# A recurrent layer in two chains: wider state sums, a shifted copy on another engine, and larger output pieces

## The chip, the cores and the metric

The kernel runs on all 8 cores of one Trainium2 chip. Each core does the whole network for 2 of the 16 images; the cores do not talk to each other. The metric is device time in microseconds (us) of the slowest core, from one execution to the next the same program on the same data. Engines of a core: TensorE (PE in the profile: matmul, PEld: its weight loads), VectorE (DVE), ScalarE (ACT), GpSimd (POOL), SyncE (SP) and the DMA queues.

## The reference

Four layers run one after the other on x of shape (16, 32, 256, 256), fp32. Each adds its result to x after a group norm. Layers 0 to 2 are a binary 3x3 convolution, a spectral mixing of 16x16 modes, and a predicted depthwise 3x3 convolution. The change touches only layer 3, a recurrence along the skewed width:

```python
skewed[:, :, row, row + col] = x[:, :, row, col]          # row h is shifted right by h
i2s = einsum('oc,bchy->bohy', W2, skewed) + b2             # input part, first 256 columns
def step(carry, xt):                                       # 256 steps, one column each
    pc, ph = carry                                         # each (b, 32, 256 rows)
    s2s = W1_prev @ (ph shifted down by one row) + W1_cur @ ph + b1
    o, f, i = sigmoid of three quarters of (xt + s2s); gg = tanh of the fourth
    nc = f * pc + i * gg
    nh = o * tanh(nc)
out = x + hs                                               # hs: nh of all steps, (b, 32, 256, 256)
```

A row h sees no input before step h, so at step t the rows above t all hold the same state as one another.

## The kernel before

The first three layers run in `conv_phase`, `modes_phase` and `conv_phase` again, about 682 us in all. `lstm_phase` (from line 1005) is the recurrent layer; only it is changed.

**Layout.** The state `hid` has a ring of 8 step slots, each 257 columns wide, one column a row. Its lower 64 partitions (LOW: 2 images x 32 channels) hold the hidden state, its upper 64 (HIGH) the same state shifted by one row. So one matmul with the weight tile `wh` gives both recurrent terms. The image `img` holds rows 0 to 127 in LOW and rows 128 to 255 in HIGH; it is loaded in parts that end at the rows in `PARTS`, each part in two DMAs (one for each half), issued by SyncE one after the other. `chunk` holds the output, 32 columns of all rows, in two buffers.

**Live rows.** `rows(t)` is the number of rows computed at step t: 9 at first, 8 more every 8 steps, 256 at the end. Rows above are filled by copies of the last one.

**Chains.** While no more than `ALONE` rows are live there is one chain. After that (from step 40 in this kernel) the rows are cut at `border(t)`, and chain 0 (below the border) and chain 1 (above) go through the same work in turn, so that the engines can work on one while the other waits. The border is 29, 45, 61, 77, 93, 109 and 128 in the seven stretches of 32 steps from step 32 on. A chain's step is:

1. TensorE: two state sums (line 1154, k = 0 and 1, each 128 gates wide, with as many columns as the chain has rows). A matmul of fp32 shows as two passes in the trace, each with its own weight load, so a chain's state sums are four passes. Behind them it puts a share of the input sums of four steps later (line 1141, blocks of up to 32 rows by 4 steps, so up to 128 columns).
2. ScalarE: two gates (line 1176), the tanh of the sums.
3. VectorE: `fc` (line 1229), `ig` (1232), `cell` (1235), three products and sums.
4. ScalarE: tanh of the cell (line 1181).
5. VectorE: the hidden state into LOW, then into HIGH with the shift (line 1245); every eighth step also the copies for the new rows (1251, 1255).

Between 3 and 5 VectorE writes an output piece of the batch of four steps before (`output`, lines 1274 and 1277): 32 rows by 4 steps, always all eight pieces of a batch, live rows or not. For the first `EARLY` = 12 batches VectorE only halves the state (1274), and GpSimd adds the image (line 1307) once all of it is loaded. For later batches VectorE does both in one instruction (1277).

**What sets the order.** Every engine's instructions are written out by hand and each engine takes them in that order; semaphores (`hid_ready`, `sums_ready`, `gates_ready`, `cell_ready`, `tanh_ready`) hold them back. In each step ScalarE does gates, tanh of chain 0 and then gates, tanh of chain 1; TensorE does chain 0's sums and then chain 1's; VectorE chain 0 and then chain 1. SyncE stores each finished chunk of 32 columns.

## Time and profile before

| | us |
|---|---|
| median of 3 runs | 1563.92 (1562.82 to 1565.27) |
| the profiled execution | 1576.77 |
| its span, slowest core (7) | 1575.0 |
| spans of the eight cores | 1558.5 to 1575.0 |
| busy on that core: TensorE matmuls | 1228.0 (78%) |
| VectorE | 997.6 (63%) |
| weight loads | 872.2 (55%) |
| ScalarE | 543.2 (34%) |
| GpSimd | 115.8 (7%) |

Busy times are of one execution and of the slowest core. Matmuls are pipelined and their ends are modelled, so a busy TensorE is not one at its peak. The granted clock is a share of 2.4 GHz: 0.50 is 1.2 GHz. A wait in brackets behind a row is the time in which the engine had nothing to do before it, and what ended it.

### The profile page before, as it was taken

What the parts mean: (1) busy time and instruction counts of PE and PEld (TensorE: products, weight loads), DVE (VectorE), ACT (ScalarE), POOL (GpSimd) and SP (SyncE); (2) the same over time, 40 slices, a digit from 0 to 9 for tenths busy, and PEclk for the clock granted to TensorE, in tenths of its full rate; (3) what the DMA queues carried; (4) which work ended last, traced back from release to release, by engine and by line L of the source; (5) the groups of instructions that cost most, each with busy time, mean ns of one, the idle gap of its engine ahead of it and who ended that gap; (6) DMA issues with size and microseconds to landing.
All of it is one profiled execution on the core that took longest, in us unless ns stands there. A gap on an engine that the chain in (4) does not pass through costs nothing.

```text
span 1575.0 us, 18210 instructions; the slowest of 8 cores (1558.5 to 1575.0 us)
## 1 busy us (share of the span) xinstructions
PE 1228.0 (78%) x5832; PEld 872.2 (55%) x5832; DVE 997.6 (63%) x3600; ACT 543.2 (34%) x1712; POOL 115.8 (7%) x169
## 2 busy tenths in 40 slices
PE   0698999571979999924558999999999988876662
PEld 0232333151734443313447899889999987775552
DVE  4345221444736452223558899898898998998995
ACT  0121222314531412212224444444444444444442
POOL 0111110002421112100100000000000000000000
PEclk9987888675779999955555555555555566779995
DMA  9698695789944457669630030300300202202203
GB/s 196 159 258 237 174 324 148 198 201 154 190 110 122 121 134 195 169 128 198 115 51 3 1 54 1 54 1 1 54 1 15 41 1 27 28 1 26 29 1 54
DMA packets 250240, 156.45 MB, mean 99 GB/s; under 512 B 141888, under 2 KB 241792, under 8 KB 250112
## 3 DMA queue, kind: packets, MB, share of 16 engines
q1 hardware_dynamic: 230320, 119.62, 37.2%
q0 software_dynamic: 10368, 34.09, 8.0%
q10 hardware_dynamic: 9456, 1.57, 0.6%
q8 instruction: 47, 0.77, 0.2%
q14 instruction: 49, 0.40, 0.1%
HBM read 70.56 MB, written 50.59 MB: 77 GB/s over the span
## 4 chain that ended last, share of the span: by engine, by line
DVE 32%; PE 15%; ACT 3%; issue 3%; DMA 2%; SPq 0%; DVEq 0%
DVE hid_ls L1245 10%; PE sums_ls L1154 10%; DVE ig_ls L1232 5%; DVE cell_ls L1235 5%; DVE chunk_ls L1277 5%; PE sums_ls L1141 5%; DVE fc_ls L1229 4%; DMA img_ls<-x 2%; ACT tc_ls L1181 2%; DVE chunk_ls L1274 1%; ACT gate_ls L1176 1%; DVE hid_ls L1251 0%; DVE cell_ls L1255 0%; SPq L1099 0%; SPq L1095 0%
## 5 line engine op out<-in xcount | busy, mean ns | idle before, releaser
L1154 PE MATMUL sums_ls<-hid_ls,wh 128*128 128x128 f32 (+23 forms) x1888 | 466.0, 391 | 151.0 <-DVE hid_ls L1245 117.4
L1154 PEld LDWEIGHTS sums_ls<-hid_ls,wh 128*128 128x128 f32 x1888 | 402.3, 297 | 201.3 <-DVE hid_ls L1245 99.4
L352 PE MATMUL cps_l<-xb_l,wf_l 128*64 128x512 f32 x744 | 367.8, 654 | 0.0
L1141 PE MATMUL sums_ls<-img_ls,wx 128*128 128x128 f32 (+13 forms) x1360 | 348.4, 382 | 14.6 <-DMA img_ls<-x 14.6
L1176 ACT ACTIVATE gate_ls<-sums_ls,bias 128x128 f32<-128x128 f32 (+23 forms) x944 | 280.0, 313 | 119.6 <-PE sums_ls L1154 93.3
L1141 PEld LDWEIGHTS sums_ls<-img_ls,wx 128*128 128x128 f32 (+1 forms) x1360 | 295.4, 288 | 17.8 <-DMA img_ls<-x 8.2
L1181 ACT ACTIVATE tc_ls<-cell_ls 64x45 f32<-64x45 f32 (+11 forms) x472 | 124.9, 265 | 375.0 <-DVE cell_ls L1235 375.0
L1245 DVE SCALAR_TENSOR_TENSOR hid_ls<-gate_ls,tc_ls 64x128 f32<-64x128 f32 (+23 forms) x944 | 218.1, 231 | 22.9 <-ACT tc_ls L1181 1.1
L500 ACT ACTIVATE oc_l<-cps_l,nb_l 128x512 f32<-128x512 f32 x128 | 87.7, 687 | 340.1 <-PE cps_l L352 299.9
L350 PE MATMUL cps_l<-xa,wf_l 128*64 128x512 f32 x384 | 194.9, 661 | 3.3 <-issue 2.8
L672 DVE BATCH_NORM_STATS2 ost_l<-oc_l 128x6 f32<-128x512 f32 x128 | 81.8, 682 | 175.4 <-ACT oc_l L500 174.8
L350 PE MATMUL cps_l<-xa_l,wf_l 128*64 128x512 f32 x384 | 184.5, 646 | 0.0
L1277 DVE SCALAR_TENSOR_TENSOR chunk_ls<-hid_ls,img_ls 64x128 f32<-64x128 f32 (+7 forms) x466 | 154.6, 341 | 6.4
L1229 DVE SCALAR_TENSOR_TENSOR fc_ls<-gate_ls,cell_ls 64x45 f32<-64x45 f32 (+11 forms) x472 | 108.0, 229 | 78.4 <-ACT gate_ls L1176 65.7
L1232 DVE SCALAR_TENSOR_TENSOR ig_ls<-gate_ls 64x45 f32<-64x45 f32 (+11 forms) x472 | 109.8, 233 | 23.4 <-ACT gate_ls L1176 16.2
L350 PEld LDWEIGHTS cps_l<-xa_l,wf_l 128*64 128x64 f32 x384 | 55.7, 146 | 120.1 <-issue 119.9
L1235 DVE SCALAR_TENSOR_TENSOR cell_ls<-fc_ls,ig_ls 64x45 f32<-64x45 f32 (+11 forms) x472 | 108.2, 229 | 16.2
L350 PEld LDWEIGHTS cps_l<-xa,wf_l 128*64 128x64 f32 x384 | 54.2, 149 | 112.6 <-issue 110.9
L352 PEld LDWEIGHTS cps_l<-xb_l,wf_l 128*64 128x64 f32 x744 | 106.5, 148 | 0.0
L530 DVE BATCH_NORM_STATS2 ist_l<-xa_l 128x6 f32<-128x512 f32 x64 | 41.0, 682 | 37.3 <-DMA xa_l<-in_x_dram 37.3
L530 DVE BATCH_NORM_STATS2 ist_l<-xa 128x6 f32<-128x512 f32 x64 | 40.4, 683 | 32.5 <-DMA xa<-in_x_dram 22.5
L390 PE MATMUL yps_l<-ew,gs_l 128*128 128x256 f32 x192 | 52.5, 420 | 8.2 <-ACT gs_l L464 5.7
(155 smaller groups left out, 611.1 us busy)
## 6 DMA issues: line engine op xcount, KB each, us to landing
x<-oc_l SPq DMA_DIRECT2D x252, 128.0 KB, 4.2
xb_l<-xa POOLq DMA_DIRECT2D x64, 258.0 KB, 4.9
xb_l<-xa_l POOLq DMA_DIRECT2D x64, 258.0 KB, 4.8
out_dram<-chunk_ls SPq DMA_DIRECT2D x15, 1024.0 KB, 16.6
img_ls<-x SPq DMA_DIRECT2D x4, 2560.0 KB, 36.9
xa<-in_x_dram SPq DMA_DIRECT2D x32, 256.0 KB, 11.5
xa_l<-in_x_dram SPq DMA_DIRECT2D x32, 256.0 KB, 11.7
xa<-x SPq DMA_DIRECT2D x8, 1024.0 KB, 12.5
```

The source lines that it names most:

```text
L350: ins = nc.tensor.matmul(cps[0:2 * C, b], wf[u][:, dw], xa[u][:, k:k + GK, dw:dw + W], **f)
L352: ins = nc.tensor.matmul(cps[2 * C:P, b], wf[u][:, dw], copy_b[:, :, dw:dw + W], **f)
L500: nc.scalar.activation(oc[o][:, GK * g:GK * (g + 1)], cps[:, (2 * h + g) % 4], ACT.Identity, bias=nb[u][:, 0:1]).then_inc(evac, 1)
L1141: nc.tensor.matmul(sums[:, c, m % 2, k, a - r0:b - r0], tile(wx[half], k)[used], x, start=a == r0, stop=False, skip_group_check=True)
L1154: nc.tensor.matmul(sums[:, c, m % 2, k, 0:r1 - r0, tau], tile(wh, k), hid[:, (t - 1) % RING, r0:r1], start=False, stop=True, skip_group_ch ...
L1176: nc.scalar.activation(gate[k][:, r0:r1], sums[:, c, t // BATCH % 2, k, 0:r1 - r0, t % BATCH], ACT.Tanh, bias=bias[:, k:k + 1]).then_inc(g ...
L1181: nc.scalar.activation(tc[:, r0:r1], cell[:, r0:r1], ACT.Tanh, scale=0.5).then_inc(tanh_ready[c], 1)
L1229: v.scalar_tensor_tensor(out=fc[:, now], in0=gate[0][LOW, now], scalar=1.0, in1=cell[:, now], op0=ALU.add, op1=ALU.mult)
L1232: v.scalar_tensor_tensor(out=ig[:, now], in0=gate[0][HIGH, now], scalar=1.0, in1=gate[1][HIGH, now], op0=ALU.add, op1=ALU.mult).then_inc(p ...
L1235: v.scalar_tensor_tensor(out=cell[:, now], in0=fc[:, now], scalar=0.5, in1=ig[:, now], op0=ALU.mult, op1=ALU.add).then_inc(cell_ready[c], 1)
L1245: ins = v.scalar_tensor_tensor(out=h[of, r0 + shift:r1 + shift], in0=gate[1][LOW, now], scalar=1.0, in1=tc[:, now], op0=ALU.add, op1=ALU.mult)
L1277: ins = v.scalar_tensor_tensor(out=to, in0=of, scalar=0.5, in1=x, op0=ALU.mult, op1=ALU.add)
```

## The change

- The state sums of a single chain and of chain 1 now always stream 128 columns (`width`), whatever rows are live; chain 0's stay at the border's width. The extra columns go into parts of PSUM that nobody reads before they are written again.
- `ALONE` becomes 65: there is one chain up to step 63, two from step 64.
- From step 64 on VectorE writes the hidden state into LOW only. ScalarE copies it into HIGH with the shift (`shift`), chain 1's copy of the step before behind chain 0's two gates, chain 0's copy behind chain 1's two gates. TensorE's state sums wait for these copies (`shift_ready`): chain 0's for chain 0's, chain 1's for both.
- Outputs: GpSimd does nothing any more in the loop. VectorE writes only the live rows of a batch, in pieces of 64 rows by 4 steps that add the image at once, one to four pieces a batch (`pieces`). The rows that are not live in a chunk of 32 steps are written during the next 32 steps (`late`, `late_output`), 8 or 16 rows by 32 steps in one instruction, from two edge columns that ScalarE keeps for every batch (`edge`). In a single chain they come behind the hidden state; with two chains, outputs between chain 0's cell and its hidden state, late pieces between chain 1's.
- The image parts end at rows 9, 32, 64, 96, 128; input sums use all 128 partitions from the start and wait only for the rows that they read. A chunk is stored once its late pieces are there.

```diff
-ALONE = 48
 EPOCH = 32
+ALONE = 2 * EPOCH + 1
-PARTS = (0, 16, 48, 88, HALF)
+PARTS = (0, 9, 32, 64, 96, HALF)
-EARLY = 12
-ALL = 2 * EPOCH
+PIECE = 64
...
+        def pieces(m):
+            live = CW * (BATCH * m // CW + 1)
+            return [(half, a, min(a + PIECE, live - HALF * half, HALF))
+                    for half in range(2) for a in range(0, min(live - HALF * half, HALF), PIECE)]
+        def late(n):
+            live, r = CW * (n + 1), 16 if n == 0 else 8
+            two = [(slice(0, P), a, a + r) for a in range(live, HALF, r)]
+            return two + [(HIGH, a, a + r) for a in range(max(live - HALF, 0), min(live, HALF) if n < 4 else HALF, r)]
+        def late_at(t):
+            n, i = t // CW - 1, t % CW
+            if t // CW == 1:
+                i = t - CW - 8
+                i = i // 4 * 3 + i % 4 - 1 if i >= 0 and i % 4 else -1
+            return (n, late(n)[i]) if n >= 0 and 0 <= i < len(late(n)) else None
...
+        def width(c, t):
+            return border(t) if c == 0 and t >= first_of[1] else HALF
...
@@ SyncE
-                sp.wait_ge(added, min(batches, EARLY))
-                if batches > EARLY:
-                    sp.wait_ge(finished, batches - EARLY)
+                sp.wait_ge(finished, (n + 1) * CW // BATCH)
+                if late(n):
+                    sp.wait_ge(filled, last_late(n))
...
@@ TensorE
-                used = LOW if BATCH * m < ALL else slice(0, P)
-                while PARTS[parts_in.n] < (b if BATCH * m < ALL else HALF):
+                while PARTS[parts_in.n] < min(b, HALF):
...
                     pe.wait_ge(hid_ready[0], done(0, t))
-                    if t > first_of[1] and (c == 1 or grows(t)):
-                        pe.wait_ge(hid_ready[1], done(1, t) - 1)
+                    if t > first_of[1]:
+                        pe.wait_ge(shift_ready[0], done(1, t) - 1)
+                        if c == 1 or grows(t):
+                            pe.wait_ge(hid_ready[1], done(1, t) - 1)
+                            pe.wait_ge(shift_ready[1], done(1, t) - 1)
                     for k in range(2):
-                        nc.tensor.matmul(sums[:, c, m % 2, k, 0:r1 - r0, tau], tile(wh, k), hid[:, (t - 1) % RING, r0:r1],
+                        nc.tensor.matmul(sums[:, c, m % 2, k, 0:width(c, t), tau], tile(wh, k), hid[:, (t - 1) % RING, r0:r0 + width(c, t)],
...
@@ ScalarE
+            def shift(c, t, r0, r1):
+                if c == len(chains(t)) - 1 and t + 1 < STEPS:
+                    r1 = rows(t + 1)
+                act.wait_ge(hid_ready[c], done(c, t) + (c == 0))
+                nc.scalar.activation(hid[HIGH, t % RING, r0 + 1:r1 + 1], hid[LOW, t % RING, r0:r1], ACT.Copy).then_inc(shift_ready[c], 1)
...
                 gates(*now[0][:1], t, *now[0][1:])
+                if t > first_of[1] and not grows(t):
+                    shift(1, t - 1, *chains(t - 1)[1][1:])
                 cell_tanh(0, t, *now[0][1:])
+                if t % BATCH == 0 and 0 < t <= STEPS - CW:
...
+                    for of, at in ((LOW, rows(t0) - 1), (HIGH, rows(t0))):
+                        ins = nc.scalar.copy(edge[of, t0:t], hid[of, t0 % RING:t0 % RING + BATCH, at])
                 if len(now) == 2:
                     gates(1, t, *now[1][1:])
+                    shift(0, t, *now[0][1:])
                     cell_tanh(1, t, *now[1][1:])
+                    if t + 1 == STEPS or grows(t + 1):
+                        shift(1, t, *now[1][1:])
...
@@ VectorE
-                for of, shift in ((LOW, 0), (HIGH, 1)):
+                for of, shift in ((LOW, 0), (HIGH, 1))[:1 if t >= first_of[1] else 2]:
...
+            def late_output(n, piece):
...
+                h = edge[of, t0:t0 + CW].rearrange("p (a t) -> p a t", a=1).broadcast_to([lanes, b - a, CW])
+                v.scalar_tensor_tensor(out=chunk[of, n % 2, a:b], in0=h, scalar=0.5, in1=cells[of, a:b, PAD + t0:PAD + t0 + CW],
+                                       op0=ALU.mult, op1=ALU.add).then_inc(filled, 1)
...
+                for c, r0, r1 in now:
                     new_cell(c, t, r0, r1)
-                    if m:
-                        for i in ((2 * tau + c,) if len(chains(t)) == 2 else (2 * tau, 2 * tau + 1)):
-                            output(m - 1, i)
+                    if c == 0 and len(now) == 2 and m and tau < len(pieces(m - 1)):
+                        output(m - 1, tau)
+                    if c == 1 and late_at(t):
+                        late_output(*late_at(t))
                     new_hidden(c, t, r0, r1)
+                if len(now) == 1:
+                    if m and tau < len(pieces(m - 1)):
+                        output(m - 1, tau)
+                    if late_at(t):
+                        late_output(*late_at(t))
...
@@ GpSimd
-            for m in range(EARLY):
-                pl.wait_ge(halved, m + 1)
-                nc.gpsimd.tensor_tensor(to, to, cells[:, :, PAD + t0:PAD + t0 + BATCH], ALU.add).then_inc(added, 1)
```

## Rows read from the trace of the kernel before

**Rows 1.** The page, strip of 40 equal slices: the clock granted to TensorE, in tenths.

```profile
PEclk9987888675779999955555555555555566779995
```

**Rows 2.** Windows, core 7: stretch, length, busy us (instructions) by engine, clock, DMA, GB/s.

```profile
700.70:824.50 123.80, 61.80 (x224) 52.83 (x224) 61.44 (x297) 31.73 (x120) 11.15 (x9) 0.50 0.72 126
824.50:899.70 75.20, 66.48 (x254) 58.85 (x254) 61.46 (x305) 35.48 (x144) 3.75 (x3) 0.50 0.04 6
899.70:994.30 94.60, 90.94 (x382) 85.34 (x382) 85.10 (x406) 46.51 (x192) 0.00 (x0) 0.50 0.15 23
994.30:1095.00 100.70, 98.11 (x410) 90.64 (x410) 90.65 (x405) 49.42 (x192) 0.00 (x0) 0.50 0.14 22
1095.00:1203.20 108.20, 105.31 (x478) 102.90 (x478) 96.11 (x405) 52.60 (x192) 0.00 (x0) 0.50 0.13 20
1203.20:1316.10 112.90, 103.03 (x494) 99.08 (x493) 101.67 (x405) 51.43 (x192) 0.00 (x0) 0.58 0.12 19
1316.10:1434.40 118.30, 91.83 (x538) 86.12 (x538) 107.13 (x406) 52.11 (x192) 0.00 (x0) 0.79 0.18 19
1434.40:1554.66 120.26, 76.09 (x472) 64.15 (x470) 110.19 (x396) 51.05 (x190) 0.00 (x0) 0.90 0.17 18
```

**Rows 3.** Timeline, one chain of nine rows: start us, us, engine, line, out<-in xcount [idle].

```profile
706.24 0.93 PEld L1154 LDWEIGHTS sums_ls<-hid_ls,wh 128*128 128x128 f32 x4 [1.46 <-DVE hid_ls L1245]
706.24 1.02 PE L1154 MATMUL sums_ls<-hid_ls,wh 128*128 128x9 f32 x4 [1.37 <-DVE hid_ls L1245]
706.87 0.27 ACT L1176 ACTIVATE gate_ls<-sums_ls,bias 128x9 f32<-128x9 f32 x1 [1.05 <-PE sums_ls L1154]
707.29 0.27 ACT L1176 ACTIVATE gate_ls<-sums_ls,bias 128x9 f32<-128x9 f32 x1 [0.16 <-PE sums_ls L1154]
708.24 0.34 DVE L1245 SCALAR_TENSOR_TENSOR hid_ls<-gate_ls,tc_ls 64x9 f32<-64x9 f32 x2 [0.28 <-ACT tc_ls L1181]
708.63 0.60 PE L1154 MATMUL sums_ls<-hid_ls,wh 128*128 128x9 f32 x2 [0.80 <-DVE hid_ls L1245]
```

**Rows 4.** Timeline of TensorE: the first input sums, and those for step 8.

```profile
698.10 1.04 PE L1141 MATMUL sums_ls<-img_ls,wx 64*128 64x36 f32 x4 [6.45 <-DMA img_ls<-x]
720.30 0.69 PE L1141 MATMUL sums_ls<-img_ls,wx 64*128 64x68 f32 x2 [8.14 <-DMA img_ls<-x]
720.92 1.02 PE L1154 MATMUL sums_ls<-hid_ls,wh 128*128 128x9 f32 x4
```

**Rows 5.** Timeline, steps 25 and 26: a burst of GpSimd beside one chain.

```profile
772.86 6.13 POOL L1307 TENSOR_TENSOR chunk_ls<-chunk_ls,img_ls 128x512 f32<-128x512 f32 x5 [87.85 <-DMA img_ls<-x]
773.07 1.09 DVE L1229 SCALAR_TENSOR_TENSOR fc_ls<-gate_ls,cell_ls 64x33 f32<-64x33 f32 x1 [1.05 <-ACT gate_ls L1176]
779.46 1.06 PE L1154 MATMUL sums_ls<-hid_ls,wh 128*128 128x33 f32 x4 [5.81 <-DVE hid_ls L1245]
```

**Rows 6.** Timeline, the same step: state sums and gates of 33 rows.

```profile
772.08 1.06 PE L1154 MATMUL sums_ls<-hid_ls,wh 128*128 128x33 f32 x4 [0.86 <-DVE hid_ls L1245]
772.75 0.72 ACT L1176 ACTIVATE gate_ls<-sums_ls,bias 128x33 f32<-128x33 f32 x2 [1.22 <-PE sums_ls L1154]
```

**Rows 7.** Groups by shape: busy us, mean ns of one, idle before (stretches of steps 0, 64, 224).

```profile
L1245 DVE SCALAR_TENSOR_TENSOR hid_ls<-gate_ls,tc_ls 64x9 f32<-64x9 f32 x16 | 2.6, 160 | 1.3 <-ACT tc_ls L1181 1.1
...
L1181 ACT ACTIVATE tc_ls<-cell_ls 64x45 f32<-64x45 f32 x32 | 7.8, 242 | 21.6 <-DVE cell_ls L1235 21.6
...
L1245 DVE SCALAR_TENSOR_TENSOR hid_ls<-gate_ls,tc_ls 64x128 f32<-64x128 f32 x78 | 22.2, 285 | 2.5
L1277 DVE SCALAR_TENSOR_TENSOR chunk_ls<-hid_ls,img_ls 64x128 f32<-64x128 f32 x57 | 20.9, 367 | 0.8
L1277 DVE SCALAR_TENSOR_TENSOR chunk_ls<-hid_ls,img_ls 64x36 f32<-64x36 f32 x2 | 0.4, 210 | 0.1
```

**Rows 8.** Timeline near step 239 at full clock: weight loads, and two gates after a tanh.

```profile
1488.00 0.52 PEld L1154 LDWEIGHTS sums_ls<-hid_ls,wh 128*128 128x128 f32 x4 [0.90 <-DVE hid_ls L1245]
1489.08 0.60 ACT L1176 ACTIVATE gate_ls<-sums_ls,bias 128x128 f32<-128x128 f32 x2
```

More of the change, by code:

```diff
@@ L1080, in grows, with last_late @@
             return t > first_of[1] and border(t) > border(t - 1)
+        def pieces(m):
[12 more added lines that the diff above has]
+            return (n, late(n)[i]) if n >= 0 and 0 <= i < len(late(n)) else None
+        def last_late(n):
+            return sum(len(late(k)) for k in range(n + 1))
+        def width(c, t):
+            return border(t) if c == 0 and t >= first_of[1] else HALF
         both = (LOW, HIGH)
@@ L1265, in output @@
                 h = hid[both[half], t0 % RING:t0 % RING + BATCH].rearrange("p t r -> p r t")
-                if i == 0 and at == 0 and t0 >= 2 * CW:
-                    dve.wait_ge(stored[buf], 32 * (t0 // CW // 2))
+                if i == 0:
+                    c = len(chains(t0 + BATCH - 1)) - 1
+                    dve.wait_ge(hid_ready[c], done(c, t0 + BATCH - 1) + (c == 0))
+                    if at == 0 and t0 >= 2 * CW:
+                        dve.wait_ge(stored[buf], 32 * (t0 // CW // 2))
+                while PARTS[parts_in.n] < r1:
+                    dve.wait_ge(img_loaded[parts_in.n], 32)
+                    parts_in.next()
                 for a, b in ((r0, live), (live, r1)):
@@ L1278, in output @@
-                if i == 7:
-                    ins.then_inc(halved if m < EARLY else finished, 1)
+                    ins = v.scalar_tensor_tensor(out=chunk[both[half], buf, a:b, at:at + BATCH], in0=of, scalar=0.5,
+                                                 in1=cells[both[half], a:b, PAD + t0:PAD + t0 + BATCH], op0=ALU.mult, op1=ALU.add)
+                if i == len(pieces(m)) - 1:
+                    ins.then_inc(finished, 1)
+            def late_output(n, piece):
+                of, a, b = piece
+                lanes, t0 = of.stop - of.start, CW * n
+                dve.wait_ge(edge_kept, (n + 1) * CW // BATCH)
+                while parts_in.n < len(PARTS) - 1:
+                    dve.wait_ge(img_loaded[parts_in.n], 32)
+                    parts_in.next()
+                h = edge[of, t0:t0 + CW].rearrange("p (a t) -> p a t", a=1).broadcast_to([lanes, b - a, CW])
+                v.scalar_tensor_tensor(out=chunk[of, n % 2, a:b], in0=h, scalar=0.5, in1=cells[of, a:b, PAD + t0:PAD + t0 + CW],
+                                       op0=ALU.mult, op1=ALU.add).then_inc(filled, 1)
@@ L1291, in _ @@
                     new_hidden(c, t, r0, r1)
-            dve.wait_ge(hid_ready[1], done(1, STEPS - 1))
-            for i in range(8):
+                if len(now) == 1:
[3 more added lines that the diff above has]
+                        late_output(*late_at(t))
+            for c in range(2):
+                dve.wait_ge(shift_ready[c], done(1, STEPS - 1))
+            for i in range(len(pieces(STEPS // BATCH - 1))):
```

44 lines of the change are left out of this document (18 added, 26 removed).

## The prediction

> **What bounds the kernel now.** I read the strip of the page first, then busy times stage by stage over the recurrent layer, then single steps. The recurrent layer begins near 682 us and runs to the end. The strip [rows 1] shows TensorE's clock at half (1.2 GHz) through the middle of this layer and nearly full (2.4 GHz) only in its last fifth. The stages [rows 2] are cut where chain 0's cell tanh of steps 0, 40, 64, 96, 128, 160, 192 and 224 starts, and at the last tanh. Divided by their steps they give 3.10, 3.13, 2.96, 3.15, 3.38, 3.53, 3.70 and 3.76 us a step. From step 64 to 160 TensorE is busy 96% to 97% at 1.2 GHz and VectorE about 90%: both are near their limit. From 192 on VectorE is busy 91% and TensorE is not the limit. Up to step 40 no engine is full: one chain runs matmul, gate, cell, tanh, hidden in turn, 2.39 us a step at nine rows [rows 3].
>
> **The first forty steps: loading.** The first input sums start when 16 rows of both halves have landed, the sums for step 8 when 48 have, and there TensorE stands still 8.1 us [rows 4]. Between the two landings 32 rows of both halves took 22.2 us, 0.69 us a row. The new parts end at 9 and 32 rows: the first lands 7 x 0.69 = 4.9 us earlier, the second 16 x 0.69 = 11.1 us earlier, near 709.2. Work reaches that point near 708, so almost no stall is left. But VectorE now also waits there, for its first output, ahead of the next step's cell: the next state sums start near 711.2, where they started at 720.9 before. Gain 9.7 us.
>
> **GpSimd's adds go.** GpSimd does five adds in a burst at 772.9; VectorE's product beside it takes 1.09 us, where the same shape class takes 0.16 at nine rows [rows 5, 7]. The step around that burst took 7.4 us from one state sum to the next (772.08 to 779.46 [rows 5, 6]); the links of [rows 3] at 33 rows, an output and the hops give 2.7 or less: about 5 lost, and each of the seven later single adds stretches one VectorE instruction by about 1.1 us. Nothing in a single chain hides that. Nine of the twelve adds lie before step 40: 5.2 + 4 x 1.15 = 9.8 us gained. Bounds: 5 (only the burst) and 11.2 (every add's whole time).
>
> **Padding the single chain.** A state sum streams 9 to 41 columns before and 128 after. The gate starts 0.63 us after the sum's first pass at 9 columns [rows 3] and 0.67 at 33 [rows 6]: 1.67 ns a column. The second gate starts 0.42 us later. Padded, both start up to 119 x 1.67 = 0.20 us later, on the path. Outputs move from between cell and hidden (about 0.1 us exposed a step) to behind the hidden state, under more than 1 us in which VectorE waits for the gates. Net +0.05 us a step, +1.7 us over the other 34 steps; bounds 0 and +0.2 a step (7 us).
>
> **Steps 40 to 63 become one chain.** By the links of [rows 3] with 57 rows: hop 0.05, second gate start 1.25, gate and hop 0.32, product 0.24, cell 0.24, tanh and hop 0.29, two hidden writes 0.43, growth 0.06: 2.88 against 3.13 us. The late pieces (64 x 512 elements, about 0.7 us by the plain slope below) lie in the 1.2 us gap. Gain 24 x 0.24 = 5.8 us. All of the layer before step 64: 9.7 + 9.8 - 1.7 + 5.8 = 23.6 us gained.
>
> **From step 64: a ring through ScalarE.** This is the part that I weigh most. VectorE loses two hidden writes a step, and has fewer, larger outputs. But ScalarE's order becomes: both gates of chain 0, shift of chain 1 (step before), tanh 0, both gates of chain 1, shift of chain 0, tanh 1. Chain 1's state sums wait for its shift, which is queued behind chain 0's second gate; chain 0's next sums wait for the other shift, queued behind chain 1's second gate. So sum 0, gates 0, shift 1, sum 1, gates 1, shift 0, sum 0 form a closed ring, in which the chains no longer overlap on TensorE and ScalarE. Half of it at 45 rows and 1.2 GHz: second gate starts 1.05 + 36 x 1.67 ns = 1.11 us after the sum's first pass [rows 3, 6]; the next ScalarE instruction starts about 0.10 before the gate's end (two gates of 0.35 take 0.60 together [rows 8]), 0.19 later; the shift is taken as a tanh of that width, 0.24 [rows 7]; hop to TensorE 0.05, as from VectorE [rows 3]. Sum 1.59. The other half has 128 columns: 1.25 + 0.48 = 1.73. Ring 3.32 us, against 2.96. With the width it grows by 0.03 per half and epoch: 3.40 (was 3.15), 3.48 (3.38), and 3.60 for steps 160 to 183 with the odd long run of input sums between (was 3.45). Cost: 32 x 0.36 + 32 x 0.25 + 32 x 0.10 + 24 x 0.15 = 11.5 + 8 + 3.2 + 3.6 = 26.3 us. The shift is not shown before; its bounds are 0.16 (a nine-row VectorE write) and 0.29 (a gate at 33 rows, the second of the pair in [rows 6]), that is -0.16 to +0.10 us a step. Less VectorE work gives nothing here: its eight instructions of 0.2 us, its outputs and its stalls fit into 3.3 us.
>
> The Trainium skill ("TensorE: Matmul & The Clock Gate", section on the 16 sub-arrays, engine queue depths) says that TensorE can pull weight loads ahead while ScalarE's queue is strictly first in, first out. By the second half the ring stands, as I sum it. By the first half, a pull ahead of the wait would shorten it. In [rows 3] load and matmul start together after the wait, so the sum goes without it; it is the third rival.
>
> **When the clock is full.** Before, the stretch of steps 160 to 191 is the first with more than half clock (0.58), with state sums 93 wide and TensorE at its limit; 192 to 223 has 0.79. After, the sums of chain 1 are wider but the ring leaves gaps. I take these as nearly cancelling and put the rise at step 184. With full clock the passes follow 0.13 us apart [rows 8], the ring is about 2.8 us and VectorE decides. An output of 64x256: 64x128 takes 0.367 and 64x36 0.210 [rows 7], 1.7 ns an element, so 0.58 (bounds 0.37 and 0.73). Step at 128 and 117 rows: eight instructions 2.23, output 0.60 with its split, one uncovered tanh 0.37 (tanh 0.30 and two hops), hops and growth 0.24: 3.44. The same count with ten instructions and two outputs gives 3.79 for before, where 3.76 is measured. Steps 192 to 223: 2.08 + 0.56 + 0.38 + 0.24 = 3.26 against 3.70. Steps 184 to 191: 3.3 against 3.76 (the end of its stage is slower than its mean). Late fills (64x256 plain, about 0.42 by 0.160 at 9 and 0.285 at 128 elements [rows 7]) replace the second tanh stall. Gain: 8 x 0.46 + 32 x 0.44 + 32 x 0.34 = 3.7 + 14.1 + 10.9 = 28.7 us.
>
> **Sum.** -23.6 + 26.3 - 28.7 = -26.0, and the end (four outputs for eight, one more shift) 0. The profiled execution took 1576.8 us around a span of 1575.0, 12.9 above the median 1563.9; I carry the difference over to the median: 1538 us.
>
> **Rivals.** (1) Full clock from step 128, because the padding counts for more than the gaps. For it: TensorE was 97% busy there. Against: the ring idles it. VectorE then decides: 2.98 instead of 3.48 over 32 steps, 3.15 instead of 3.60 over 24: -27, 1511 us. (2) Slower: the ring holds and full clock is never held. Steps 184 to 255 then run on the ring at 3.65 to 3.78 instead of 3.3 to 3.44, 8 x 0.35 + 32 x 0.49 + 32 x 0.34 = 29 us: 1567; with shifts at a gate's 0.29 us, 0.1 a step over 192 steps, 1586. It is slower as soon as the ring stays above 3.7 us at 192. For it: the strip follows how full TensorE is. Against: before, 0.79 to 0.90 was granted at 3.7 us a step with narrower sums. (3) The weight loads are pulled ahead of the wait, 0.21 us per half, 0.43 x 120 steps = 52 us: 1486. (4) The early gains are half: 1550.
>
> **Chances.** Forecast 0.55 (its own range 1522 to 1554), rival 1 0.17, rival 2 0.12, rival 3 0.07, rival 4 0.09. Range 1500 to 1564: leaves out rival 3 and nearly all of rival 2. A difference of 0.2% (3 us) is what a measurement can tell from none. Slower: rival 2 less a little, 0.11. Same: 0.05. Faster: 0.84.
>
> **What would show it.** Steps of 3.3 us from 64 to 96, ScalarE's shift followed at once by state sums that had waited for it, TensorE idle before both chains' sums; the clock at half until about 184, then steady; VectorE below 80% in the middle; the first stall near 709 us; no GpSimd work beside VectorE. The prediction is wrong if the steps from 64 to 128 are no longer than 3.0 us, or the clock rises before step 160.

## The result: 0.85% slower, where 1.7% faster was forecast

The changed kernel takes 1577.9 us (median of 6 runs) against 1564.6 us for the kernel before in the same runs: a ratio of 1.0085, 95% interval 1.0055 to 1.0115. The forecast was 1538 us, its range 1500 to 1564. The kernel before was run again beside each group of experiments, with medians between 1562.6 and 1566.9 us; each ratio below is against the runs beside it. A few executions in which one die ran slower are left out of the ratios, though not of the medians.

The stages of the recurrent layer in the profile after (core 2, the slowest), cut at the same steps as [rows 2] (length, then busy us of TensorE, weight loads, VectorE, ScalarE, GpSimd with counts, clock, DMA share, GB/s):

```profile
681.50:791.10 109.60, 59.94 (x222) 50.40 (x222) 41.27 (x232) 34.31 (x139) 0.00 (x0) 0.50 0.77 134
791.10:860.80 69.70, 41.03 (x159) 35.63 (x160) 35.66 (x149) 22.55 (x84) 0.00 (x0) 0.50 0.19 31
860.80:981.10 120.30, 98.89 (x382) 85.91 (x382) 62.42 (x302) 70.95 (x273) 0.00 (x0) 0.50 0.12 18
981.10:1104.00 122.90, 105.74 (x410) 91.83 (x409) 68.64 (x303) 74.24 (x272) 0.00 (x0) 0.50 0.12 18
1104.00:1228.90 124.90, 115.93 (x479) 105.26 (x478) 76.23 (x310) 77.66 (x273) 0.00 (x0) 0.51 0.11 18
1228.90:1347.10 118.20, 101.69 (x494) 92.31 (x494) 80.38 (x307) 78.73 (x273) 0.00 (x0) 0.63 0.13 19
1347.10:1451.80 104.70, 76.91 (x538) 69.01 (x537) 84.59 (x310) 76.34 (x272) 0.00 (x0) 0.96 0.18 21
1451.80:1555.60 103.80, 70.96 (x472) 59.96 (x470) 86.71 (x300) 74.53 (x254) 0.00 (x0) 0.94 0.15 21
```

Divided by steps and set beside the forecast (difference of a stage from the kernel before, us):

| steps | before, us a step | after, us a step | forecast difference | measured difference |
|---|---|---|---|---|
| 0 to 39 | 3.10 | 2.74 | -17.8 with the first load | -14.2, and the first load about -4 |
| 40 to 63 | 3.13 | 2.91 | -5.8 | -5.5 |
| 64 to 95 | 2.96 | 3.76 | +11.5 | +25.7 |
| 96 to 127 | 3.15 | 3.84 | +8.0 | +22.2 |
| 128 to 159 | 3.38 | 3.90 | +3.2 | +16.7 |
| 160 to 191 | 3.53 | 3.69 | -0.1 | +5.3 (median of the cores +0.7) |
| 192 to 223 | 3.70 | 3.27 | -14.1 | -13.6 |
| 224 to 255 | 3.75 | 3.25 | -10.9 | -16.0 |

The profiled cores reach the recurrent layer at different times, so stages are compared and not spans. From the issue of the first load to the first tanh of a cell it is 16.8 us before and 12.7 after, in the median of the cores. (The last stage of [rows 2] ends with the last tanh and the one above where it starts; the table has both cut at its start.) The stages add up to about +21 us on this core, +16 in the median of the cores; less the 4 us of the first load that is +17 and +12, beside the +13.3 us of the runs. Only steps 160 to 191 differ much between the cores: 3.42 to 3.69 us a step, at 0.81 to 0.63 of the clock, and the profiled core is the extreme one.

VectorE fell from 90% busy to 52% in steps 64 to 95, TensorE from 96% to 82%, and the steps became longer all the same: the mark of a chain of waits. In steps 128 to 159 TensorE still reads 93% busy, so busy time alone does not tell there; e13 to e15 below do.

The chain itself, two chains' turn near step 68 (timeline: start us, us, engine, line, what, how many [idle before it, ended by]). L1182 are state sums, L1204 gates, L1212 the shifted copy:

```profile
877.04 0.93 PEld L1182 LDWEIGHTS sums_ls<-hid_ls,wh 128*128 128x128 f32 x4 [0.57 <-issue]
877.07 1.06 PE L1182 MATMUL sums_ls<-hid_ls,wh 128*128 128x45 f32 x4 [0.30 <-ACT hid_ls L1212]
...
877.39 0.18 DVE L1294 SCALAR_TENSOR_TENSOR hid_ls<-gate_ls,tc_ls 64x28 f32<-64x28 f32 x1
877.74 0.73 ACT L1204 ACTIVATE gate_ls<-sums_ls,bias 128x45 f32<-128x45 f32 x2 [0.38 <-PE sums_ls L1182]
...
878.49 0.23 ACT L1212 ACTIVATE hid_ls<-hid_ls 64x28 f32<-64x28 f32 x1
...
878.86 1.20 PE L1182 MATMUL sums_ls<-hid_ls,wh 128*128 128x128 f32 x4 [0.29 <-ACT hid_ls L1212]
...
879.66 0.71 ACT L1204 ACTIVATE gate_ls<-sums_ls,bias 128x28 f32<-128x28 f32 x2 [0.45 <-PE sums_ls L1182]
...
880.40 0.24 ACT L1212 ACTIVATE hid_ls<-hid_ls 64x45 f32<-64x45 f32 x1
...
880.78 1.05 PE L1182 MATMUL sums_ls<-hid_ls,wh 128*128 128x45 f32 x4 [0.49 <-ACT hid_ls L1212]
```

This is the ring of the prediction, link for link: chain 0's sums at 877.07, its gates, the copy of the other chain at 878.49, chain 1's sums at 878.86, its gates, the copy at 880.40, chain 0's sums at 880.78. Chain 1's hidden state was ready at 877.57, but its copy stood behind chain 0's two gates until 878.49. Only the ring's length is another: 1.79 + 1.92 = 3.71 us, where 1.59 + 1.73 = 3.32 was forecast. The gates start 0.67 and 0.80 us after the first pass, where 0.69 and 0.83 follow from [rows 3] and [rows 6]. What is longer is what comes behind them: the copy starts 0.02 to 0.03 us after the second gate's end and not 0.10 before it, and the sums start 0.14 us after the copy's end and not 0.05.

### The profile page after: what moved, and what is told of

Its sections match the earlier page's. It is cut to its first block, busy times and chain, and to the rows that moved or that the text cites. A ratio compares the mean times of both kernels' runs of the same rounds, so it can differ in the third digit from the quotient of the medians.

```text
span 1576.0 us, 18022 instructions; the slowest of 8 cores (1556.4 to 1576.0 us)
## 1 busy us (share of the span) xinstructions
PE 1175.1 (75%) x5736; PEld 817.6 (52%) x5736; DVE 819.0 (52%) x2787; ACT 681.7 (43%) x2136; POOL 100.9 (6%) x157
## 4 chain that ended last, share of the span: by engine, by line
PE 26%; DVE 14%; ACT 11%; issue 4%; DMA 2%; SPq 0%; DVEq 0%
PE sums_ls L1182 22%; ACT gate_ls L1204 6%; PE sums_ls L1166 4%; DVE ig_ls L1281 3%; DVE cell_ls L1284 3%; ACT hid_ls L1212 3%; DVE hid_ls L1294 3%; ACT tc_ls L1216 2%; DVE chunk_ls L1326 2%; DVE fc_ls L1278 2%; DMA img_ls<-x 2%; ACT edge_ls L1231 0%; DVE chunk_ls L1340 0%; DVE cell_ls L1304 0%; DVE hid_ls L1300 0%
## 5 line engine op out<-in xcount | busy, mean ns | idle before, releaser
L1182 PE MATMUL sums_ls<-hid_ls,wh 128*128 128x128 f32 (+5 forms) x1792 | 451.1, 397 | 202.6 <-ACT hid_ls L1212 120.4
L1182 PEld LDWEIGHTS sums_ls<-hid_ls,wh 128*128 128x128 f32 x1792 | 359.0, 281 | 283.1 <-issue 150.7
L1204 ACT ACTIVATE gate_ls<-sums_ls,bias 128x109 f32<-128x109 f32 (+26 forms) x896 | 275.8, 324 | 206.6 <-PE sums_ls L1182 169.4
L1166 PE MATMUL sums_ls<-img_ls,wx 128*128 128x128 f32 (+10 forms) x1360 | 307.8, 350 | 1.2 <-DMA img_ls<-x 1.1
L1166 PEld LDWEIGHTS sums_ls<-img_ls,wx 128*128 128x128 f32 x1360 | 279.9, 274 | 1.6 <-DVE bias L1271 1.2
L1278 DVE SCALAR_TENSOR_TENSOR fc_ls<-gate_ls,cell_ls 64x45 f32<-64x45 f32 (+13 forms) x448 | 103.2, 230 | 174.3 <-ACT gate_ls L1204 170.2
L1216 ACT ACTIVATE tc_ls<-cell_ls 64x45 f32<-64x45 f32 (+13 forms) x448 | 120.0, 268 | 150.7 <-DVE cell_ls L1284 150.7
L1294 DVE SCALAR_TENSOR_TENSOR hid_ls<-gate_ls,tc_ls 64x61 f32<-64x61 f32 (+28 forms) x512 | 114.6, 224 | 81.3 <-ACT tc_ls L1216 77.3
L1281 DVE SCALAR_TENSOR_TENSOR ig_ls<-gate_ls 64x45 f32<-64x45 f32 (+13 forms) x448 | 105.0, 234 | 65.1 <-ACT gate_ls L1204 62.0
L1284 DVE SCALAR_TENSOR_TENSOR cell_ls<-fc_ls,ig_ls 64x45 f32<-64x45 f32 (+13 forms) x448 | 103.5, 231 | 15.4
L1212 ACT ACTIVATE hid_ls<-hid_ls 64x128 f32<-64x128 f32 (+20 forms) x384 | 104.0, 271 | 13.0 <-DVE cell_ls L1304 2.3
## 6 DMA issues: line engine op xcount, KB each, us to landing
xa_l<-in_x_dram SPq DMA_DIRECT2D x32, 256.0 KB, 10.2
```

What stands on the lines that cost most here:

```text
L1166: nc.tensor.matmul(sums[:, c, m % 2, k, a - r0:b - r0], tile(wx[half], k), x, start=a == r0, stop=False, skip_group_check=True)
L1182: nc.tensor.matmul(sums[:, c, m % 2, k, 0:width(c, t), tau], tile(wh, k), hid[:, (t - 1) % RING, r0:r0 + width(c, t)], start=False, stop=T ...
L1204: nc.scalar.activation(gate[k][:, r0:r1], sums[:, c, t // BATCH % 2, k, 0:r1 - r0, t % BATCH], ACT.Tanh, bias=bias[:, k:k + 1]).then_inc(g ...
L1212: nc.scalar.activation(hid[HIGH, t % RING, r0 + 1:r1 + 1], hid[LOW, t % RING, r0:r1], ACT.Copy).then_inc(shift_ready[c], 1)
L1216: nc.scalar.activation(tc[:, r0:r1], cell[:, r0:r1], ACT.Tanh, scale=0.5).then_inc(tanh_ready[c], 1)
L1278: v.scalar_tensor_tensor(out=fc[:, now], in0=gate[0][LOW, now], scalar=1.0, in1=cell[:, now], op0=ALU.add, op1=ALU.mult)
```

## The experiments

The theory: the ring through ScalarE sets steps 64 to 191. The main rival: the padded sums at TensorE's low clock do. All changes below are to the changed kernel unless said otherwise.

**e1, the copy back on VectorE.**

```diff
+SHIFT_FROM = 256
...
-                for of, shift in ((LOW, 0), (HIGH, 1))[:1 if t >= first_of[1] else 2]:
+                for of, shift in ((LOW, 0), (HIGH, 1))[:1 if t >= SHIFT_FROM else 2]:
```

and the same bound at ScalarE's copies and at TensorE's waits for them, so that with 256 steps none is left.

> The changed kernel with one part undone: VectorE writes the shifted copy in every step again, TensorE waits for the hidden state alone. Padding, single chain to step 63, large outputs, parts and late pieces stay. Ring theory (state sums of each chain wait behind the other chain's gates and the copy on ScalarE): without the ring steps 64 to 95 fall from 3.76 us to about 2.8, 96 to 127 from 3.84 to 3.0, 128 to 159 from 3.90 to 3.2, 160 to 191 from 3.69 to 3.4, and from 192 on VectorE's two more instructions cost 3.27 to 3.8 and 3.30 to 4.0: about 1531 us. Rival (the padded sums and TensorE's low clock made the loss): steps 64 to 159 stay above 3.6 us and the time is 1578 us or more, since VectorE has more to do.

Measured: 1551.2 us, ratio 0.9927 (0.9911 to 0.9943). Its windows of steps 64 to 223, by stage:

```profile
866.00:961.00 95.00, 91.07 (x381) 84.97 (x380) 74.89 (x370) 50.31 (x206) 0.00 (x0) 0.50 0.19 23
961.10:1062.10 101.00, 93.99 (x412) 85.18 (x411) 82.73 (x371) 51.15 (x209) 0.00 (x0) 0.57 0.16 22
1062.10:1170.40 108.30, 93.56 (x481) 87.58 (x480) 91.28 (x378) 51.33 (x209) 0.00 (x0) 0.67 0.18 20
1170.40:1285.80 115.40, 88.88 (x489) 81.91 (x489) 96.85 (x375) 52.01 (x209) 0.00 (x0) 0.75 0.14 19
1285.80:1407.00 121.20, 89.07 (x539) 81.76 (x538) 103.37 (x378) 53.90 (x209) 0.00 (x0) 0.82 0.14 18
```

The padding stayed and the loss went: 2.98, 3.16, 3.38 and 3.61 us a step, within 0.08 of the kernel before, so the main rival falls. My size was wrong by 20 us: I had expected 2.8 to 3.4, less than before, for the fewer and larger outputs. They gave nothing here. VectorE's waits in steps 64 to 95 of e1 (us in total, times, longest):

```profile
DVE hid_ls L1298 <- ACT tc_ls L1219: 10.2, 33, 0.3
DVE fc_ls L1282 <- ACT gate_ls L1207: 1.2, 1, 1.2
```

VectorE is busy 74.9 us there, 10.2 less than in the kernel before (85.1), and it waits 10.2 us for tanhs, where before it waited for none: where an output piece stood between cell and hidden state, there is now a stall of about its length. For gates it waited 1.4 us in all in the stage, in both kernels. In steps 128 to 159 it is the same (8.4 us of waits for tanhs, 1.0 for gates). So VectorE's order sets these steps in the main, though TensorE reads 96% busy at half clock in steps 64 to 95.

**e2, e1 without the padding.**

```diff
-            return border(t) if c == 0 and t >= first_of[1] else HALF
+            return chains(t)[c][2] - chains(t)[c][1]
```

> The kernel of e1 with the padding undone too: state sums as wide as the live rows. If padding brings the full clock earlier, the granted clock of steps 128 to 191 is lower here than in e1 and those steps 0.1 to 0.3 us longer, while steps 0 to 63 are 0.15 us shorter each (10 us): about 1533 us in all. If padding only costs latency, clock and steps from 128 on are as in e1 and the time is 10 us less than e1.

Measured: 1542.9 us, ratio 0.9871 (0.9856 to 0.9887), 8 us less than e1. Its windows of steps 64 to 191:

```profile
855.80:949.60 93.80, 90.20 (x382) 85.39 (x382) 75.37 (x370) 48.31 (x209) 0.00 (x0) 0.50 0.22 23
949.60:1051.20 101.60, 98.70 (x410) 90.84 (x409) 82.81 (x371) 51.34 (x208) 0.00 (x0) 0.50 0.20 22
1051.20:1160.00 108.80, 106.46 (x478) 103.07 (x478) 91.29 (x378) 54.11 (x208) 0.00 (x0) 0.50 0.18 20
1160.00:1275.20 115.20, 107.22 (x499) 102.27 (x498) 96.98 (x376) 53.09 (x209) 0.00 (x0) 0.56 0.16 19
```

The padding does raise the granted clock without the ring: 0.57, 0.67 and 0.75 in e1 against 0.50, 0.50 and 0.56 here. It buys nothing: the stages differ by 0.6 us at most from step 96 on. It costs 0.15 us a step up to 39 and 0.12 up to 63, about 8.6 us together, as latency of the single chain, and 1.6 us in steps 64 to 95. Both halves of the expectation were partly right; the time went with the second.

**e3, ScalarE's copy from step 192 on only.** VectorE writes both halves before that.

```diff
+SHIFT_FROM = 192
...
-                for of, shift in ((LOW, 0), (HIGH, 1))[:1 if t >= first_of[1] else 2]:
+                for of, shift in ((LOW, 0), (HIGH, 1))[:1 if t >= SHIFT_FROM else 2]:
```

and the same bound at ScalarE's copies and at TensorE's waits for them.

> The changed kernel, but ScalarE takes over the shifted copy only from step 192 on. Ring theory: steps 64 to 191 as in e1, 192 to 255 as in the changed kernel (3.27 and 3.30 us): about 1495 us. Rival (padding and clock): 1570 us or more.

Measured: 1517.5 us, ratio 0.9707 (0.9689 to 0.9724). The stages are e1's up to 191 and the changed kernel's after it (3.27 and 3.25 us a step), as expected; the sum was too low by e1's miss. So, against the copy on VectorE, the copy on ScalarE gains 0.5 to 0.6 us a step where the clock is full and loses 0.5 to 0.8 where it is half.

**e4, one instruction moved.**

```diff
+                if t > first_of[1] and not grows(t):
+                    shift(1, t - 1, *chains(t - 1)[1][1:])
                 gates(*now[0][:1], t, *now[0][1:])
-                if t > first_of[1] and not grows(t):
-                    shift(1, t - 1, *chains(t - 1)[1][1:])
```

> The changed kernel with one instruction moved: chain 1's copy stands ahead of chain 0's gates in ScalarE's order instead of behind them. Ring theory: one of the two links is cut, so chain 1's sums follow chain 0's input sums on TensorE at once; what is left (sums 0, sums 1, gates 1, copy 0) takes about 3.3 us at 1.2 GHz where the ring took 3.7 to 3.9: 40 to 55 us less in steps 64 to 191; from 192 on the gates of chain 0 wait for the hidden state of chain 1, up to 0.3 us a step or 19 us more: about 1545 us. Rival (padding and clock, or the copy's mere time on ScalarE): within 5 us of 1578.

Measured: 1584.7 us, ratio 1.0143 (1.0124 to 1.0161): 40 us longer than expected and 7 us longer than the changed kernel. The ring part came out: 3.30 us a step from 64, 3.40 from 96 (3.76 and 3.84 before the move). But from 192 on a step takes 3.90 instead of 3.27. The timeline of e4 there:

```profile
1380.46 0.29 ACT L1216 ACTIVATE tc_ls<-cell_ls 64x108 f32<-64x108 f32 x1 [0.35 <-DVE cell_ls L1284]
...
1380.78 0.27 DVE L1294 SCALAR_TENSOR_TENSOR hid_ls<-gate_ls,tc_ls 64x108 f32<-64x108 f32 x1 [0.36 <-ACT tc_ls L1216]
1381.08 0.29 ACT L1212 ACTIVATE hid_ls<-hid_ls 64x108 f32<-64x108 f32 x1 [0.33 <-DVE hid_ls L1294]
1381.40 0.59 ACT L1204 ACTIVATE gate_ls<-sums_ls,bias 128x109 f32<-128x109 f32 x2
...
1381.78 0.27 DVE L1278 SCALAR_TENSOR_TENSOR fc_ls<-gate_ls,cell_ls 64x109 f32<-64x109 f32 x1 [0.73 <-ACT gate_ls L1204]
```

Chain 0's gates, whose sums were ready (TensorE had begun them at 1380.25), stand behind a copy that waits for chain 1's hidden state: from the start of chain 1's tanh to the start of chain 0's gates 0.94 us, where the changed kernel takes 0.19 to 0.29 (in its trace, tanh at 1381.90 and gates at 1382.09, tanh at 1384.85 and gates at 1385.14). I had priced this at 0.3.

**e5, fewer waits on TensorE.**

```diff
-                    pe.wait_ge(hid_ready[0], done(0, t))
-                    if t > first_of[1]:
+                    if t <= first_of[1]:
+                        pe.wait_ge(hid_ready[0], done(0, t))
+                    elif c == 0:
                         pe.wait_ge(shift_ready[0], done(1, t) - 1)
-                        if c == 1 or grows(t):
-                            pe.wait_ge(hid_ready[1], done(1, t) - 1)
+                        if grows(t):
                             pe.wait_ge(shift_ready[1], done(1, t) - 1)
+                    else:
+                        pe.wait_ge(shift_ready[1], done(1, t) - 1)
```

> The changed kernel, but TensorE's state sums wait only for the last semaphore that they need (the copies on ScalarE; they imply the hidden states). In the changed kernel the copy's end and the first pass that waited for it are 0.13 to 0.14 us apart, where VectorE's write and a sum that waits for one semaphore are 0.05 apart. If the two to four waits make the difference, each half of the ring is 0.08 us shorter: steps 64 to 175 0.16 us less each, steps from 192 on about 0.1 less, 1553 us in all. If the hop from ScalarE itself is that long, nothing changes: 1578.

Measured: 1553.2 us, ratio 0.992 (0.9898 to 0.9941). The timeline of e5 in the stretch of steps 64 to 95:

```profile
881.80 0.24 ACT L1214 ACTIVATE hid_ls<-hid_ls 64x45 f32<-64x45 f32 x1
...
882.09 1.09 PE L1184 MATMUL sums_ls<-hid_ls,wh 128*128 128x45 f32 x4 [0.24 <-ACT hid_ls L1214]
```

The copy ends at 882.04 and the sums start at 882.09: 0.05 us, the hop of the forecast. The traces of the kernel before, the changed one, e1, e5 and e11 agree, over all cores: where TensorE stood still for a hidden state or a copy, the first pass begins 0.05 to 0.06 us after its end with one semaphore to wait for and 0.14 to 0.15 with two, three or four. In e5 itself the sums of chain 0 wait for two where the border between the chains has just moved (5 steps), and take 0.14 there. The kernel before had it too. In its timeline chain 1's sums, with two waits, begin at 1459.62, 0.14 us after VectorE's write, and chain 0's, with one, at 1461.47, 0.06 after:

```profile
1458.94 0.54 DVE L1245 SCALAR_TENSOR_TENSOR hid_ls<-gate_ls,tc_ls 64x105 f32<-64x105 f32 x2
1459.62 0.66 PE L1154 MATMUL sums_ls<-hid_ls,wh 128*128 128x105 f32 x4 [0.74 <-DVE hid_ls L1245]
1460.83 0.58 DVE L1245 SCALAR_TENSOR_TENSOR hid_ls<-gate_ls,tc_ls 64x128 f32<-64x128 f32 x2
1461.47 0.71 PE L1154 MATMUL sums_ls<-hid_ls,wh 128*128 128x128 f32 x4 [0.75 <-DVE hid_ls L1245]
```

A step from 64 takes 3.64 instead of 3.76, and the three stages up to 159 are 11 us shorter. The rest comes with the clock, which is higher from step 160 on: on the profiled core 160 to 191 takes 103.0 us at 0.89 of the clock, where the changed kernel's took 118.2 at 0.63. The window of those steps in e5:

```profile
1227.60:1330.60 103.00, 79.08 (x500) 69.59 (x499) 79.36 (x307) 73.44 (x273) 0.00 (x0) 0.89 0.14 21
```

The changed kernel's core is the extreme one there. The medians of the cores are 104 and 113 us, so this stage gives about 9 us and the last two 4. Waits that other waits implied cost more (25 us) than the whole result's difference.

**e6, the copy as another instruction.**

```diff
-                nc.scalar.activation(hid[HIGH, t % RING, r0 + 1:r1 + 1], hid[LOW, t % RING, r0:r1], ACT.Copy).then_inc(shift_ready[c], 1)
+                nc.scalar.copy(hid[HIGH, t % RING, r0 + 1:r1 + 1], hid[LOW, t % RING, r0:r1]).then_inc(shift_ready[c], 1)
```

> The changed kernel with the shifted copy as ScalarE's COPY instruction in place of an activation with the function Copy. In the changed kernel the copy starts only when the gate before it has ended, while the COPY of the edge columns starts 0.09 us before the end of the tanh ahead of it. If the kind of instruction makes the difference, each half of the ring is 0.1 us shorter and the time about 1555 us; if it is that the copy follows a gate, or its own wait, nothing changes: 1578.

Measured: 1572.5 us, ratio 1.0032 (1.0009 to 1.0055). A step from 64 takes 3.73 us, and the copy still starts 0.02 us after the gate's end. The kind of instruction is not the cause; the few us less were not followed up.

**e13, e14, e15: where the copy is written.** Three kernels on e5's base (`spare` is a new tile of 128 partitions):

```diff
-                nc.scalar.activation(hid[HIGH, t % RING, r0 + 1:r1 + 1], hid[LOW, t % RING, r0:r1], ACT.Copy).then_inc(shift_ready[c], 1)
+                nc.scalar.activation(spare[LOW, r0 + 1:r1 + 1], hid[LOW, t % RING, r0:r1], ACT.Copy).then_inc(shift_ready[c], 1)
```

and the same with `HIGH`, `HIGH` and with all partitions. All three leave out the update of HIGH from step 64 on; the order of the work and its waits stay.

> e5 with the shifted copy read from the lower 64 partitions and written into a spare tile on the same lower 64; the upper state is not updated from step 64 on, so that recurrent term is left out. In the changed kernel no copy began before the gate ahead of it had ended (23 ns after it at the least, 378 of 378), while a gate begins 0.10 us before a gate or tanh ends. If crossing from the lower to the upper partitions prevents the overlap, it is there now (the copy starts 0.1 us before the gate's end) and a step of 64 to 95 takes 3.64 - 0.2 = 3.44 us; if copying behind a gate prevents it, nothing changes.

> The same with read and write on the upper 64 partitions (the upper state is left out of date). If it is a start at partition 64 that prevents the overlap, it is absent here and present in e13; if it is the crossing, it is present in both; if it is following a gate, absent in both.

> The same with all 128 partitions read and written (the upper state is left out of date). If a change in the number or place of partitions between one instruction and the next prevents the overlap, it is present here, absent in e13 and e14, and a step of 64 to 95 takes about 3.44 us.

Measured: 1519.1, 1557.6 and 1515.0 us (one execution each), steps from 64 to 95 of 3.36, 3.63 and 3.37 us. The timeline of e13:

```profile
879.91 0.30 ACT L1207 ACTIVATE gate_ls<-sums_ls,bias 128x45 f32<-128x45 f32 x1
880.11 0.21 ACT L1215 ACTIVATE spare_ls<-hid_ls 64x28 f32<-64x28 f32 x1
...
880.38 1.22 PE L1185 MATMUL sums_ls<-hid_ls,wh 128*128 128x128 f32 x4
```

and of e14:

```profile
881.74 0.73 ACT L1207 ACTIVATE gate_ls<-sums_ls,bias 128x45 f32<-128x45 f32 x2 [0.31 <-PE sums_ls L1185]
...
882.49 0.22 ACT L1215 ACTIVATE spare_ls<-hid_ls 64x28 f32<-64x28 f32 x1
```

In e13 the copy starts at 880.11, 0.10 us before its gate ends; in e14 at 882.49, 0.02 us after. Over the whole trace no copy of e14 started earlier than 0.02 us after the gate (378 copies), while the median one of e13 and of e15 started 0.10 before. Crossing partitions is not it (e14 does not cross and does not overlap), nor a change in their number (e13 changes it and overlaps), nor following a gate. What the copies that do not overlap share, those of e14 and of the changed kernel, is that they write from partition 64 on, behind a gate that writes from partition 0. The other direction is in the traces as well: in e4, where gates follow a copy into HIGH, none of 1528 on the eight cores began earlier than 0.02 us after the copy, though gates behind a tanh begin 0.09 before its end. The edge copies of the changed kernel, the same instruction twice, show both: the one into LOW begins 0.10 before the end of the tanh ahead (448 of 448), the one into HIGH 0.01 after the one into LOW, and the gates behind it 0.02 after at the earliest. So neither the instruction that writes from partition 64 nor the one behind it overlaps. Whether it is the upper half itself or the change of the first partition stays open: nowhere do two instructions that write from partition 64 follow one another. With the hop and this put right the ring measures 3.36 us, where the forecast said 3.32.

e13 also shows what the clock is worth to the ring. Steps 128 to 159 of its cores 1 and 4, in the same execution:

```profile
1084.00:1178.50 94.50, 76.37 (x478) 67.48 (x478) 73.94 (x310) 62.31 (x273) 0.00 (x0) 0.88 0.15 23
1082.40:1195.50 113.10, 110.36 (x478) 105.03 (x478) 76.09 (x310) 70.38 (x273) 0.00 (x0) 0.50 0.12 19
```

That is 2.95 us a step at 0.88 of the clock and 3.53 at 0.50. And at 0.50 the links count here as well: e14's cores at that clock take 3.80, so the copy's late start costs 0.27 a step in this stage too, whatever TensorE's busy share reads.

**e9 and e10, two early terms alone, on the kernel before.** e9 has only the new parts; e10 leaves out GpSimd's adds and has SyncE wait for `halved` in their place.

```diff
-PARTS = (0, 16, 48, 88, HALF)
+PARTS = (0, 9, 32, 64, 96, HALF)
```

```diff
-            for m in range(EARLY):
...
-                pl.wait_ge(halved, m + 1)
-                nc.gpsimd.tensor_tensor(to, to, cells[:, :, PAD + t0:PAD + t0 + BATCH], ALU.add).then_inc(added, 1)
```

> The kernel before with the new image parts alone (ends at rows 9, 32, 64, 96, 128). By the prediction's first term the state sums of step 6 start 9.7 us earlier and nothing else moves; here VectorE does not wait for the second part at step 4, so up to 1 us more: 10 us less than before, 1555 us. If the load is hidden anyway, 1565.

> The kernel before without GpSimd's twelve adds: the first 48 columns of the output lack the image. By the prediction's second term the step with the burst of five adds takes 2.8 instead of about 7.4 us and each later add's 1.1 us goes: 9.8 us less up to step 39, 2 more in steps 40 to 51, 12 us less than before in all, 1553. If the adds only overlap idle time, 1565.

Measured: 1552.2 us, ratio 0.9905 (0.9884 to 0.9925), and 1551.0 us, ratio 0.9895 (0.9879 to 0.9912). Both are somewhat more than forecast: 14.9 us (11.8 to 18.2) and 16.4 us (13.8 to 19.0) against 10 and 12. Their stages bear out the forecast amounts: e9's first forty steps took 2.93 instead of 3.10 us (6.8 us, and the first load about 5: 12.1 us from its issue to the first tanh instead of 16.8), and its stall at the second part is, in e9's timeline,

```profile
690.89 0.69 PE L1141 MATMUL sums_ls<-img_ls,wx 64*128 64x68 f32 x2 [0.98 <-DMA img_ls<-x]
```

0.98 us, where [rows 4] has 8.14. e10's first stages took 2.87 and 3.02 us a step, 9.2 and 2.6 us less. The rest lies ahead of the recurrent layer, where cores differ by more than that, or in how the slowest core falls.

**e7, e8, e11, e12: where the turn to ScalarE should lie.** e7 is e3 with narrow sums before 192. e8 pads from 96 and turns at 160. e11 is e8 with e5's waits. e12 is e11 turned at 128. The width in e7 is

```diff
-            return border(t) if c == 0 and t >= first_of[1] else HALF
+            return border(t) if c == 0 and t >= first_of[1] else HALF if t >= 192 else chains(t)[c][2] - chains(t)[c][1]
```

with 96 for 192 in the others, whose `SHIFT_FROM` is 160, 160 and 128.

> e3 (copy on ScalarE from step 192 on) with state sums as wide as the live rows before step 192 and padded after. By e1 against e2 the padding costs 0.15 us a step up to 63 and gives a higher clock but no time in 96 to 191: 9 us less than e3, 1508 us. If the clock that padding brings matters at the turn to the ring at 192, the steps after it are longer than 3.27 and the time is 1515 or more.

> As e7, but the padding from step 96 on and ScalarE's copy from step 160 on. If the clock, raised by the padding (0.67 in steps 128 to 159 of e1), holds at the turn, steps 160 to 191 take 3.15 us instead of 3.6 and the time is about 1495 us. If the ring's gaps bring the clock down to half, they take 3.9 instead of 3.6 and the time is about 1518.

> e8 (copy on ScalarE from step 160, padding from 96) with e5's single waits on TensorE. e5 took 3.22 us in steps 160 to 191, at 0.89 of the clock, and 3.20 from 192 on, e8 3.58 and 3.27: so about 1508 - 11 - 4 = 1493 us. If the clock falls at the turn in spite of the shorter ring, 1504.

> As e11, with ScalarE's copy from step 128 on. At half clock the ring takes 3.81 us there (e5) against 3.40 on VectorE (e8), at full clock about 3.0. If the 0.70 of the clock that padding gives in steps 128 to 159 holds at the turn: 1493 - 13 = 1480 us. If the ring's gaps bring it down to half: 1493 + 13 = 1506 us, and the clock of steps 128 to 159 reads 0.50.

| | turn at | time, us | ratio to before (95%) | steps 128 to 159 | 160 to 191 | 192 to 223 |
|---|---|---|---|---|---|---|
| e7 | 192 | 1510.5 | 0.9645 (0.9599 to 0.969) | 3.40 | 3.61 | 3.27 |
| e8 | 160 | 1508.6 | 0.9638 (0.9599 to 0.9676) | 3.40 | 3.58 | 3.25 |
| e11 | 160 | 1495.1 | 0.9538 (0.952 to 0.9556) | 3.40 | 3.27 | 3.20 |
| e12 | 128 | 1504.5 | 0.9603 (0.9582 to 0.9624) | 3.80 | 3.23 | 3.23 |

e8 lies between its two cases, and its cores between 3.32 and 3.62 us a step in 160 to 191. e12 shows a turn that comes too early. Its stages from 128 and from 160:

```profile
1048.50:1170.00 121.50, 116.16 (x478) 106.16 (x478) 76.12 (x310) 77.65 (x272) 0.00 (x0) 0.50 0.11 18
1170.00:1273.30 103.30, 79.98 (x494) 70.59 (x494) 79.44 (x308) 73.27 (x272) 0.00 (x0) 0.88 0.14 21
```

and e11's first of them:

```profile
1048.80:1157.70 108.90, 98.48 (x479) 93.30 (x478) 91.45 (x379) 52.24 (x209) 0.00 (x0) 0.61 0.13 20
```

With VectorE's copy the padding gives 0.61 of the clock in steps 128 to 159; with the ring it reads 0.50 and the steps are 3.80 us. Over all cores it is 0.61 to 0.74 against 0.50 to 0.57. The ring pulls down the clock that it would need. e11 is the fastest of all, 4.6% faster than the kernel before and some 83 us faster than the changed one.

## Why the prediction was wrong, by its own steps

- **What bounds the kernel before:** right from 192 on. Before that I read TensorE's 96% to 97% as a limit. But VectorE waited for gates only 1.4 to 2.2 us in each of the stages from 64 to 159, and e1 against e2 shows that a higher clock alone changed nothing from step 96 on: VectorE's order set the pace.
- **Loading, GpSimd's adds, padding, one chain to 63:** right as a sum, forecast 23.6 us and measured about 24, and for steps 40 to 63 (2.88 and 2.91 us a step). Loading (e9) and the adds (e10) gave 11 to 12 us each by their stages, forecast 9.7 and 9.8 (12 with steps 40 to 51). The padding cost 0.15 us a step (e1 against e2), within the 0.20 forecast for its latency; the net +0.05, with outputs moved out of the way, was not measured by itself. VectorE's wait for the second part, foreseen there, took 1.50 us in the trace after.
- **The ring through ScalarE:** the mechanism and its place were right (e1, e5, e13 move it link by link), the term was mis-sized, and this is the step that failed. 26.3 us forecast up to step 183, 69.9 measured in steps 64 to 191 on the profiled core and 65 in the median of the cores (the forecast's own sum for them was 22.6). Two links were taken from neighbours that differ: the hop to TensorE from a sum that waits for one semaphore, where these wait for two to four (0.05 against 0.14), though chain 1 of the kernel before, with two waits, showed 0.14 to 0.15; and the start of the copy from a gate that follows a gate (0.10 before the end against 0.02 after). Each comes twice in a step. Together 0.40 us, which with e13's 3.36 gives back the 3.76 measured.
- **The copy's bounds,** -0.16 to +0.10 us a step, were drawn around its duration alone. The duration was exact (0.24). The range should have held the start and the hop too; with 0.1 us more on each of four links over 120 steps it would have reached 1586.
- **The full clock:** put at step 184. The profiled core has 0.63 in 160 to 191 and 0.96 from 192, the others 0.70 to 0.81 and then 0.97 to 1.00. In 160 to 191 it went up and down several times (on some cores with a short rise before step 160, 0.50 to 0.53 in 128 to 159) and did not rise once, but the median core's 3.53 us a step is what the forecast makes of that stage (24 steps of 3.60 and 8 of 3.3). That two effects cancel was half right: e2 shows the padding's part, e12 the ring's.
- **The last stages:** 3.26 and 3.44 forecast, 3.27 and 3.25 measured. The first is exact, the second 6 us too long. An output takes 0.59 to 0.60 us (0.58 forecast), and one tanh is still uncovered, 0.36 us near step 236. There a step takes 3.18 us (1490.92 to 1494.10), which eight instructions (2.22), the output and the tanh fill: what was counted too much is the 0.24 for hops and growth.
- **Rival 2** (slower) came to the right side, but not by its mechanism: the clock rose. **Rival 3** fell: in the trace the weight load begins at 877.04 and the pass at 877.07, so it is pulled ahead by 0.03 us (the median of 448 sums) and not by 0.21. The Trainium skill's rule of weight loads pulled ahead ("TensorE: Matmul & The Clock Gate", section on the 16 sub-arrays) did not help across a wait here; its strict order for ScalarE's queue is what closes the ring, and the trace agrees at 878.49.

## What to carry to other kernels

When a copy moves to an idle engine, follow the order of that engine's queue around once and ask whether two chains now wait for each other: here 27% less VectorE work (85.1 to 62.4 us in steps 64 to 95) made the steps up to 27% longer. Price each link of such a ring from a row with as many waits and the same partitions, since every hop is paid in every turn, and leave out waits that another wait implies. A change that pays only at full clock should begin where the clock is full: against the copy on VectorE (e1) it lost 0.5 to 0.8 us a step before step 160 and gained 0.5 to 0.6 after 192. And look at all cores before explaining a stage near the turn of the clock: in steps 160 to 191 they differ by up to 9 us here.
